# Self-attention: the high part of the attention output copied behind exponential 3, its low part formed between products 1 and 2

**Profiler page.** How to read it: one execution, slowest core, us unless ns; L and a number is a source line. 1 busy time by engine, 2 the same in 40 slices (tenths; PEclk the granted TensorE clock), 3 DMA queues, 4 the chain that set the end, 5 groups by cost and what they waited for, 6 DMA issues and landing times. The chain is left out here.

```text
span 3262.0 us, 86316 instructions
## 1 busy us (share of the span) xinstructions
PE 3016.0 (92%) x32716; PEld 2152.8 (66%) x32716; DVE 2426.4 (74%) x4971; ACT 2022.1 (62%) x3683; POOL 1539.5 (47%) x1843
## 2 busy tenths in 40 slices
PE   4999999999999399999998399999999999999995
PEld 3666666666666278888887356666666666666664
DVE  3998999998998488888887366666666666666653
ACT  3888888888888166666665045555555555555553
POOL 4777777777777266666664022222222222222211
PEclk9999999999999699999999599999999999999996
DMA  1011111111110112112221200000000000000000
GB/s 52 31 41 35 35 34 35 35 41 35 34 35 21 55 55 61 61 61 61 61 62 50 76 26 24 31 31 31 31 31 31 31 31 24 31 31 23 18 16 27
DMA packets 93277, 125.07 MB, mean 38 GB/s; under 512 B 33186, under 2 KB 43202, under 8 KB 92482
## 3 DMA queue, kind: packets, MB, share of 16 engines
q1 hardware_dynamic: 92866, 119.56, 11.4%
HBM read 69.19 MB, written 50.33 MB: 37 GB/s over the span
## 5 line engine op out<-in xcount | busy, mean ns | idle before, releaser
L569 ACT ACTIVATE a_e<-a_scores_ps,a_score_mul 128x1024 f32<-128x1024 f32 x512 | 575.3, 1124 | 138.5 <-PE a_scores_ps L400 138.5
L681 DVE TENSOR_TENSOR a_p<-a_e,a_spread_ps 128x1024 uint8<-128x1024 f32 x512 | 597.5, 1209 | 83.1 <-PE a_spread_ps L427 83.1
L757 POOL TENSOR_TENSOR a_folded<-a_e 128x512 f32<-128x512 f32 x384 | 480.9, 1274 | 77.6 <-DVE a_z L669 53.1
L1739 ACT ACTIVATE ff_gate<-ff_g_ps,ff_bias_g 128x512 f32<-128x512 f32 x256 | 175.8, 687 | 428.5 <-PE ff_g_ps L242 426.2
L1798 DVE SCALAR_TENSOR_TENSOR ff_u<-ff_a_ps,ff_bias_a,ff_gate 128x512 f32<-128x512 f32 x256 | 191.2, 747 | 333.9 <-PE ff_a_ps L242 238.8
L1090 ACT ACTIVATE a_e<-a_scores_ps,a_score_mul 128x512 f32<-128x512 f32 x320 | 215.2, 693 | 164.9 <-PE a_scores_ps L1003 164.8
L242 PE MATMUL ff_out_ps<-ff_w_hi,ff_u_hi 128*128 128x256 f16 x1024 | 280.3, 274 | 0.0
L242 PE MATMUL ff_out_ps<-ff_w_lo,ff_u_hi 128*128 128x256 f16 x1024 | 280.1, 274 | 0.0
L242 PE MATMUL ff_out_ps<-ff_w_hi,ff_u_lo 128*128 128x256 f16 x1024 | 280.1, 274 | 0.0
L2040 POOL TENSOR_TENSOR ff_rstd<-ff_var_eps,l_half_power 128x4 f32<-128x4 f32 x32 | 32.3, 1010 | 440.4 <-DVE ff_var_eps L1784 440.4
L1204 DVE TENSOR_TENSOR a_p<-a_e,a_spread_ps 128x512 uint8<-128x512 f32 x320 | 214.0, 687 | 24.1 <-PE a_spread_ps L1024 23.9
(11 more groups left out here) (318 smaller groups left out, 8505.6 us busy)
## 6 DMA issues: line engine op xcount, KB each, us to landing
a_xs<-x_dram SPq DMA_DIRECT2D x64, 256.0 KB, 2.7
x<-a_y SPq DMA_DIRECT2D x64, 256.0 KB, 2.5
a_x_ring<-x SPq DMA_DIRECT2D x64, 256.0 KB, 2.7
x<-a_x_ring SPq DMA_DIRECT2D x64, 256.0 KB, 2.8
ff_x<-x SPq DMA_DIRECT2D x32, 512.0 KB, 3.7
out_dram<-ff_z_wide SPq DMA_DIRECT2D x32, 512.0 KB, 2.8
a_ctx<-ctx_turned_dram SPq DMA_DIRECT2D x64, 77.0 KB, 2.6
ff_ctx<-ctx_dram SPq DMA_DIRECT2D x32, 154.0 KB
```

Of the source, the lines that this page charges most:

```text
L569: nc.scalar.activation(e[:, j % 2, u], scores_ps, ACT.Exp, scale=score_mul[:, 0:1]).then_inc(s["exp_out"], 1)
L681: nc.vector.tensor_tensor(p_bytes[u], e[:, j % 2, u], spread_ps[u % 2][:].unsqueeze(2).to_broadcast([P, HU, TT, N]), ALU.mult).then_inc(s[ ...
L757: nc.gpsimd.tensor_tensor(folded[:, u], e[:, j % 2, u, :, 0], e[:, j % 2, u, :, 1], ALU.add).then_inc(s["fold_out"], 1)
L1739: nc.scalar.activation(gate[:, f % 2], g_ps[f % 2][:], ACT.Gelu, bias=bias_g[:, f:f + 1], scale=1.0 / (SZ * SW)).then_inc(s["gate_out"], 1)
```

**Old kernel.**

| | us |
|---|---|
| median of three runs (3263.96 to 3267.72) | 3266.82 |
| profiled execution, its own time | 3263.96 |
| its span in the profile | 3262.0 |
| PE busy in the span | 3016.0 (92%) |
| DVE busy | 2426.4 (74%) |
| ACT busy | 2022.1 (62%) |
| POOL busy | 1539.5 (47%) |

**Reference program.**

```python
def _attn(x, ctx, wq, wk, wv, wo, bo, dq, dk, dv, dw):      # self-attention: x = ctx = _ln(x)
    q, k, v = x @ wq, ctx @ wk, ctx @ wv                    # split into H = 16 heads of 16
    sim = einsum('bhid,bhjd->bhij', _fq(q, dq, 128.0, 8), _fq(k, dk, 128.0, 8)) * SCALE
    attn = softmax(sim, axis=-1)
    out = einsum('bhij,bhjd->bhid', _fq(attn, dw, 0.0, 8), _fq(v, dv, 128.0, 8))
    return out.transpose(0, 2, 1, 3).reshape(b, n, D) @ wo + bo
```

**Patch.** On ACT the copy `high_o` moves from behind exponential 4 to behind exponential 3, ahead of `round_k` and exponential 4. On DVE `low_o` moves from behind product 2 of the step to between products 1 and 2. No instruction is added or removed, and the order on PE and POOL stays.

```diff
 # scalar engine, emit(t, j)
                     if cur:
                         exp(t, j, 3)
-                    if prep:
-                        round_k(t + 1, j + 1)
-                    if cur:
-                        exp(t, j, 4)
                     if done:
                         high_o(t - 2, j - 2)
+                    if prep:
+                        round_k(t + 1, j + 1)
+                    if cur:
+                        exp(t, j, 4)
                     if prep:
                         widen_q(t + 1, j + 1)
                     if cur:
...
 # vector engine, emit(t, j)
                     if quant:
                         quantise(t - 1, j - 1, 0)
                         quantise(t - 1, j - 1, 1)
-                        quantise(t - 1, j - 1, 2)
                     if done:
                         low_o(t - 2, j - 2)
+                    if quant:
+                        quantise(t - 1, j - 1, 2)
                     if quant:
                         quantise(t - 1, j - 1, 3)
```

More of the change, by code:

```diff
@@ L624, in emit @@
                         exp(t, j, 3)
+                    if done:
+                        high_o(t - 2, j - 2)
                     if prep:
@@ L628, in emit @@
                         exp(t, j, 4)
-                    if done:
-                        high_o(t - 2, j - 2)
                     if prep:
```

**Outcome.** About level: a run takes 0.33% more time than it did.

The changed kernel takes 3276.92 us (median of seven runs, 3273.47 to 3280.62) against 3266.82 us (seven runs, 3262.99 to 3268.09): a ratio of 1.0033, 95% interval 1.0022 to 1.0045. It is slower by about 10 us. The profiled execution took 3274.28 us, its span is 3272.4 us, and PE's mean granted clock is 0.964 of full speed in both profiles.

What follows compares the result with a forecast made beforehand. Two loops of nearly the step's 15.7 us, DVE's own and the ACT-PE handshake, were taken to bound the self-attention. 0.47 - 0.28 = 0.19 us over 62 steps added about 12 us to 3266.8, giving 3278.5 us, range 3265 to 3289.

Steps and rivals of the forecast that it cites:

- The copy holds ACT for 0.47 us, and scores 5 starts that much later: Self-attention, ACT ahead of exponential 4: the moved high copy delays exponential 4 and the scores 5 it releases, 0.47 us a step.
- The change takes away the wait in front of `weigh_base`, and 0.28 us of the delay come back there: PE at `weigh_base`: the low part ends about 1.2 us earlier, removing 0.28 us of wait, leaving +0.19 us a step.
- Behind that point the rest of the step hangs on PE's order, and DVE's loop can take the later product 3: After `weigh_base`: nothing absorbs 0.19 us on PE; DVE tolerates a later product 3, as PE reaches spread 0 before the reciprocals.
- DVE's loop through the reciprocals: Self-attention: DVE's own work through the reciprocals back to product 0, claimed to close at nearly the step length, about 15.7 us.
- The reading that DVE runs almost without gaps: Self-attention before the change: PE and DVE both taken as running almost without gaps, each step about 15.7 us.
- 62 steps x 0.19 us = 12 us: Whole self-attention: the 0.19 us left at `weigh_base`, paid in each of 62 steps, adds about 12 us, 0.4% slower.
- The other side: Strongest not-slower case: DVE's loop sets the pace, ACT slack absorbs the scores 5 shift; about 3262 us, no own chance given.

**Why the prediction came out near the time, and which step of it failed.**

In this part, scores u and exponential u are the score matmuls on PE and the exponential on ACT of unit u; product u is the quantising product of a unit on DVE, and spread u the matmuls on PE that it needs. `weigh_base` is the first group of matmuls that overwrites the attention output of the entry before. z is the normalised input of a later entry, which also has a high part (ACT) and a low part (DVE).

It foretold 3278.5 us (range 3265 to 3289, slower with a chance of 0.67); measured were 3276.92 us. The main cause of the slower time is the high copy of the attention output in its new place on ACT: it delays exponential 4 by 0.47 us a step, with it the score matmuls of unit 5 on PE, and with them a chain through DVE that ends in idle time of PE in front of the output projection (0.22 us a step), where it had none. Steps went from 15.76 to 16.00 us, 12.3 us over 63 steps.

- **The copy holds ACT for 0.47 us, and scores 5 starts that much later.** Right. The distance from exponential 3 to exponential 4 went from 1.90 to 2.37 us. With the copy made twice the step grew by another 0.49 us and the kernel took 3309.85 us; with the copy cut to 16 of 512 columns the step was 15.73 us and the time 3260.13 us.
- **The change takes away the wait in front of `weigh_base`, and 0.28 us of the delay come back there.** The mechanism was right, the size was off. The distance from scores 5 to `weigh_base` fell by 0.44 us, from 1.48 to 1.04. The 0.28 us was the idle time of PE's matmuls, whose ends are modelled; the idle time of the weight loads at the same place (22.7 us over 51 steps, 0.45 us each) was the measure of what could come back. So after `weigh_base` only 0.47 - 0.44 = 0.03 us of the delay was left.
- **Behind that point the rest of the step hangs on PE's order, and DVE's loop can take the later product 3.** This step failed. Product 3 waits for the spread matmuls behind scores 5 and came 0.38 us later behind exponential 3 (median, 4.44 to 4.82 us), the low part of z stands behind product 3 on DVE, and PE may not start the output projection before that low part is formed, since turned z and the projection use one PSUM tile. The projection had started 0.21 us after that low part in the kernel before as well, but without cost: PE was busy until then, and scores 7 behind it waited for exponential 6. After the change PE reached scores 6 0.45 us sooner behind scores 5, while the low part of z ended only 0.11 us sooner behind it (3.06 us in place of 3.17). So most of what was won at `weigh_base` was lost again at the next wait: the piece from scores 6 to the projection grew by 0.34 us, from 0.59 to 0.93, and 0.13 us of it came back up to scores 7. The sum is 0.47 - 0.44 + 0.34 - 0.13 = +0.24 us, the measured growth of the step. With half of product 3 left out, which brings the low part of z forward, the step fell to 15.79 us and the time to 3264.9 us; with half of product 5 left out, the same work behind the projection, it stayed at 16.01 us and 3277.3 us. That DVE's loop through the reciprocals can take the delay was right: half a product less on DVE behind the projection changed nothing. The reading that DVE runs almost without gaps was not: before the change it idled 59.9 us over 51 steps, 1.17 us each, for the spread matmuls ahead of product 0.
- **62 steps x 0.19 us = 12 us.** That the time came out within 2 us was in good part luck. Two errors in the 0.19 us nearly cancelled: 0.16 us too little given back at `weigh_base`, and 0.34 - 0.13 = 0.21 us that were not in the sum at all. (62 x 0.19 us is 11.8 us, which makes 3278.6 and not 3278.5; the difference is nothing.) And 62 x 0.24 us, the measured growth, would have been 15 us; the total is 10 us. The shift is only 12.3 us between the first and the last reciprocals, mostly because the last two steps, in which the pipeline runs out, took 29.86 us against 31.59, which no run explains. The cross-attention gave about 2 us back, 1.7 of them because it began later relative to the return of PE's clock (mean 1.00 against 0.94 in its first 27.2 us).
- **The other side: the earlier release is worth more than 0.28 us and ACT's slack takes the shift of scores 5.** Its first half was true (0.44 us). Its second half was not, because the delay went round through DVE. With half of product 3 left out on top of the change, so that it no longer holds back the low part of z, the time is that of the kernel before, at a ratio of 0.9993 (0.9983 to 1.0002).
- **The low part's new place on DVE** had no gain of its own. With the high copy moved alone the step was 16.01 us (3281.4 us); `weigh_base` is then still released by the low part, but the 0.07 us by which it comes later is swallowed in front of the projection (0.85 in place of 0.93 us). With the low part moved alone DVE idles 0.65 us a step for the copy, PE about 1 us a step in front of the projection, and the kernel takes 3309.4 us.

The Trainium skill ("PSUM — Partial Sum Buffer", section "Engine vs sequencer instructions") says that the queues of ScalarE, VectorE and GpSimd are strict first-in, first-out and that TensorE's matmuls keep program order. The trace agrees: the low part of z was ready to start when its high part was done at 622.93 us, and started at 623.19, behind product 3. The same page of the Trainium skill ("PSUM bank collisions raise a hardware error") asks for a semaphore between engines by bank and not by address. The semaphore in front of the projection guards one bank; here the turned z and the projection use the same addresses of it as well, so these runs do not show which of the two would be enough. PE idles 0.22 us a step there in the profile after.

**What to carry to other kernels.**

A delay in one engine's order is not followed to the end at the next wait that absorbs it. List every instruction that the delayed one releases on other engines, and follow each to the next wait of the bottleneck engine, waits for a shared PSUM bank among them. An engine's wait that shows no idle time may still be in force, and costs as soon as the engine arrives sooner: compare the end of the releasing instruction with the start behind it. To size what a removed wait gives back on TensorE, the idle time of the weight loads was the better measure at the one place where it was tested here (0.45 us against 0.44 given back, where the matmuls showed 0.28); afterwards, the distance between the starts of two matmul groups tells it. Ahead of the release of a single shared buffer (here the score banks behind each exponential) a copy that holds its engine for 0.47 us delays the next user by all of it in every step, and what of it is paid depends on the waits behind; an experiment that halves one instruction on either side of a suspected wait shows which wait closes the loop.

**What the runs showed of the hardware that was not expected.**

- The copy of 512 columns from PSUM occupies ACT for 0.477 us up to the next start and that of 16 columns for 0.064 us (medians), though their rows last 0.61 and 0.20 us: 0.413 us over 496 columns is 0.83 ns a column. The Trainium skill ("ScalarE: Activation LUTs", section "Step-by-step: what each stage is for") gives 0.833 ns an element, and the trace agrees.
- PE starts a group 0.21 to 0.22 us after the end of the DVE instruction that it waits for in front of the projection, in every kernel measured, but 0.06 us after the end of the low part in front of `weigh_base`. In the kernels in which `weigh_base` does not wait for it, that distance is longer. The runs do not say why 0.21 and 0.06 us differ.
- PE's clock falls to 1.2 GHz (0.5 of full speed) where the self-attention runs out, and how much of the last step lies in it differs from kernel to kernel: the last step took 14.56 us at a mean of 0.88 in the change and 17.63 us at 0.71 with the high copy moved alone. The clock is not all of it: before the change it was 15.86 us at 0.89.
